# A threshold search beside a split matmul: two low halves between the counts and the decision, units from a table

## The edit

The units of a step (one, two and three times a power of two, as whole numbers, and the power as a float) come from columns of the constant tile, which took the place of a mask that nothing read; `units` no longer computes them, and their memsets are gone. VectorE's low halves of block 0 move: two stand ahead of the search's second decision instead of three, and in every further step both stand between the counts and the decision, where one stood before the decision and one behind it. So each low half that was chunk 2i + 1 ahead of and 2i + 2 behind decision i is now 2i and 2i + 1, both ahead of it. The order of TensorE, ScalarE and GpSimd is the same.

```diff
+    unit = 2 ** (29 - 2 * np.arange(15, dtype=np.int64))
+    c[:, C_UNIT:C_UNIT + 15] = unit
+    whole = (unit[:, None] * np.arange(1, 4)).astype(np.int32).reshape(1, 45)
+    c[:, C_UNIT + 16:C_UNIT + 61] = np.broadcast_to(whole, (P, 45)).copy().view(np.float32)
...
-                    def units():
-                        v.step(dve.tensor_scalar(unitf[:, :], unitf[:, :], 0.25, None, ALU.mult))
-                        v.done(dve.tensor_copy(uniti[:, :], unitf[:, :]))
+                    def units(i):
+                        return const[:, C_UNIT + 16 + 3 * i:C_UNIT + 19 + 3 * i].bitcast(I32)
...
-                        v.step(dve.tensor_scalar(more[:, :], times[:, :], unitf[:, 0:1], 4.0, ALU.mult, ALU.mult))
+                        v.step(dve.tensor_scalar(more[:, :], times[:, :], const[:, C_UNIT + i:C_UNIT + i + 1], 1.0,
+                                                 ALU.mult, ALU.mult))
...
-                    for j in range(3):
-                        v.done(dve.memset(unitf[:, j:j + 1], (j + 1) * 2.0 ** 29))
-                        v.done(dve.memset(uniti[:, j:j + 1], (j + 1) * 2 ** 29))
...
-                    candidates(3, uniti[:, :])
-                    units()
+                    candidates(3, units(0))
                     decide(0)
-                    candidates(3, uniti[:, :])
-                    units()
-                    for n in range(LAG):
-                        low(0, n)
+                    candidates(3, units(1))
+                    low(0, 0)
+                    low(0, 1)
                     for i in range(1, NSTEP):
                         if i > 1:
-                            candidates(3, uniti[:, :])
-                            units()
-                        low(*chunk(0, 2 * i - 2))
+                            candidates(3, units(i))
+                        low(0, 2 * i)
+                        low(0, 2 * i + 1)
                         decide(i)
-                        low(*chunk(0, 2 * i - 1))
                     candidates(1, one[:, :])
-                    low(*chunk(0, 2 * NSTEP - 2))
+                    low(0, 2 * NSTEP)
+                    low(0, 2 * NSTEP + 1)
```

More of the change, by code:

```diff
@@ L33 @@
 LNT = NT // LNCH
-C_ID, C_HM, C_MS, C_MT, C_ONES, C_SAME, C_COL, C_HMT, C_END = 0, 128, 144, 272, 400, 528, 656, 672, 800
+C_ID, C_HM, C_MS, C_UNIT, C_ONES, C_SAME, C_COL, C_HMT, C_END = 0, 128, 144, 272, 400, 528, 656, 672, 800
 QSGN, QKEEP, KSGN, KKEEP, KBIAS, EPSC, ONEC, ZEROC, WSGN, WKEEP, HEADC = range(11)
@@ L46, in constants @@
     c[:, C_MS:C_MS + P] = np.where(p[None, :] > p[:, None], NEG, 0.0)
-    c[:, C_MT:C_MT + P] = np.where(p[:, None] > p[None, :], NEG, 0.0)
     c[:, C_ONES:C_ONES + P] = 1.0
@@ L910, in build @@
             count = sbf("count", [P, 3])
-            unitf = sbf("unitf", [P, 3])
-            uniti = sbf("uniti", [P, 3], I32)
             flip = sbf("flip", [P, 1], I32)
```

## The program it belongs to

```python
# x: (16, 256, 128) normalized; E = 8 experts, H = 512 hidden, CAPACITY = 6
logits = einsum('bld,ed->ble', x, gate_weight)
expert_k = 4 * 128 * CAPACITY                  # 3072
kth_val = sort(logits.reshape(-1))[expert_k - 1]
gates = logits * (logits >= kth_val)
h = gelu(einsum('bld,ehd->bleh', x, w1) + b1, approximate=True)
y = einsum('bleh,edh->blde', h, w2) + b2.T
out = einsum('blde,ble->bld', y, gates)
```

## Where the time went without the edit

| | |
|---|---|
| median of 3 | 1296.11 us |
| profiled execution, its time and its span | 1296.34 us, 1294.6 us |
| TensorE busy (matmuls) | 1078.5 us, 83% |
| VectorE busy | 1066.5 us, 82% |
| ScalarE busy | 811.3 us, 63% |
| GpSimd busy | 224.5 us, 17% |
| granted TensorE clock, mean | 0.941 |
| VectorE, all low halves (256) | 173.3 us, mean 689 ns |
| the first and the last `units` of the search start at | 356.0 and 427.0 us |

### Its profile

How to read it: one execution, slowest core, us unless ns; L and a number is a source line. 1 busy time by engine, 2 the same in 40 slices (tenths; PEclk the granted TensorE clock), 3 DMA queues, 4 the chain that set the end, 5 groups by cost and what they waited for, 6 DMA issues and landing times. The chain is left out here.

```text
span 1294.6 us, 20094 instructions
## 1 busy us (share of the span) xinstructions
PE 1078.5 (83%) x6555; PEld 817.0 (63%) x6555; DVE 1066.5 (82%) x3020; ACT 811.3 (63%) x1525; POOL 224.5 (17%) x549
## 2 busy tenths in 40 slices
PE   2688888887787899999999978969888888457785
PEld 2355555554765677888888854448777777444565
DVE  6589999997476589788777774969999999969996
ACT  3466677765487788999999976745444444226341
POOL 1266666654022000000000000000000000002330
PEclk9999999999589899999999988979999999878897
DMA  3241111100000123111121100000000000000000
GB/s 114 65 166 43 50 50 51 51 26 1 1 1 1 35 84 92 48 49 49 45 64 49 49 9 1 1 1 1 1 1 1 1 1 1 1 18 1 17 23 27
DMA packets 36056, 41.69 MB, mean 32 GB/s; under 512 B 3008, under 2 KB 25264, under 8 KB 35952
## 3 DMA queue, kind: packets, MB, share of 16 engines
q1 hardware_dynamic: 35952, 40.41, 10.2%
HBM read 33.40 MB, written 7.00 MB: 31 GB/s over the span
## 5 line engine op out<-in xcount | busy, mean ns | idle before, releaser
L1207 DVE TENSOR_TENSOR ffn_hl<-ffn_hid,ffn_hh 128x512 fp32r<-128x512 f32 x256 | 173.3, 689 | 85.2 <-ACT ffn_hh L1148 83.1
L1140 ACT ACTIVATE ffn_hid<-bank,ffn_b1T 128x512 f32<-128x512 f32 x256 | 176.1, 688 | 33.6 <-PE bank L1046 26.6
L1730 ACT ACTIVATE delta_kwq<-bank 128x512 f32<-128x512 f32 x192 | 107.1, 604 | 121.1 <-DVE delta_corr L1760 82.1
L2039 POOL TENSOR_TENSOR fp_hid<-fp_silu,fp_up 128x352 f32<-128x352 f32 x32 | 34.4, 1093 | 810.1 <-ACT fp_up L1968 758.0
L1148 ACT ACTIVATE ffn_hh<-ffn_hid 128x512 fp32r<-128x512 f32 x256 | 161.9, 632 | 8.2
L671 ACT ACTIVATE att_prob<-bank 128x384 f32<-128x384 f32 x256 | 111.7, 488 | 82.0 <-PE bank L501 81.9
L766 DVE TENSOR_REDUCE att_mx<-bank 128x3 f32<-128x384 f32 x256 | 129.6, 549 | 5.1 <-PE bank L487 4.3
L1677 PE MATMUL bank<-delta_kq,delta_sel 128*128 128x256 f32 x512 | 116.2, 381 | 0.0
L729 POOL TENSOR_SCALAR_AFFINE_SELECT att_prob<-att_prob 128x256 f32<-128x256 f32 x256 | 100.2, 408 | 89.5 <-ACT att_prob L671 89.5
L1044 PE MATMUL bank<-ffn_xh,ffn_w1h 128*128 128x512 f32 x256 | 106.8, 417 | 0.0
L1677 PEld LDWEIGHTS bank<-delta_kq,delta_sel 128*128 128x128 f32 x512 | 96.2, 190 | 12.5
(11 more groups left out here) (242 smaller groups left out, 2468.2 us busy)
## 6 DMA issues: line engine op xcount, KB each, us to landing
ffnw_w1n<-gates SPq DMA_DIRECT2D x64, 256.0 KB, 3.1
att_stack<-att_halves SPq DMA_DIRECT2D x64, 128.0 KB, 2.7
att_halves<-att_xs SPq DMA_DIRECT2D x16, 256.0 KB, 2.2
x<-in_L_attn_x SPq DMA_DIRECT2D x4, 512.0 KB, 6.2
ffnw_w2n<-in_L_ffn_w SPq DMA_DIRECT2D x1, 2048.0 KB
out_x<-x SPq DMA_DIRECT2D x8, 256.0 KB, 2.2
fp4w<-ffnw_w2n SPq DMA_DIRECT2D x1, 560.0 KB, 3.1
const<-in_const SPq DMA_DIRECT2D x1, 400.0 KB
```

Of the source, the lines that this page charges most:

```text
L1140: act.activation(hid[:, n % 4, :], bank[n % 4][:, :], ACT.Gelu_apprx_tanh, bias=b1T[:, n:n + 1]).then_inc(hid_ready, 1)
L1207: dve.tensor_tensor(hl[:, n % 4, :], hid[:, n % 4, :], hh[:, n % 4, :].bitcast(F32), ALU.subtract).then_inc(hl_ready, 1)
L1730: act.activation(to[:, e:e + 2], bank[RING[m % EARLY]][:, :].rearrange("p (e m b) -> p e m b", e=2, b=B), ACT.Identity).then_inc(spread_in, 1)
```

## A guess before measuring

With the low-half ring broken, ScalarE's and TensorE's work and a two-step ring were to bound the search at 3.9 us a step; 14 steps times 0.98 us gave 13.7 us gained, so 1282.5 us, range 1278.5 to 1288.5.

## Timing with the edit

Run time went down by 0.69%.

The changed kernel takes 1286.24 us, the median of nine executions (1280.3 to 1286.92); the kernel before, beside it, 1293.42 us. The ratio, from the executions and not from the two medians, is 0.9931, 95% interval 0.9908 to 0.9953: some 9 us faster (6 to 12), where 13.6 had been forecast. The medians alone are 7.2 us apart.

A forecast was written before the change was run, and what follows sets the result against it.

The forecast's parts named there:

- the ring through the low half: Block 0 beside the threshold search: low half, counts, total, hidden chunk, low half set each 4.88 us step; the change breaks it.
- The units from the table: VectorE's pair making the units (0.21 and 0.17 us) goes; before it ran into idle time, after it would have counted.
- The new limit: Search step after the change: ScalarE's and TensorE's own work, 3.76 us, taken as 3.9; VectorE some 3.5 with waits.
- the longer ring over two steps: In the search: total, two hidden chunks, GELU, high half, low half, decision, counts; estimated at 7.5 us, near 3.75 a step.
- The sum: Gain over the search: 14 steps times 0.98 us is 13.7 us.
- what follows would neither absorb nor add to the gain: The stretch after the search is full of TensorE work, 72.4 of 75 us, so later blocks leave the gain unchanged.
- The clock: The denser search should keep its granted clock of 0.96.
- The risk named: Two low halves between counts and decision delay the decision; VectorE becomes the ring, 4.9 us a step or more, 1300 us.

## Review

### Why the prediction was right in direction and too large in size

The time fell inside the range given (1278.5 to 1288.5 us) and on the side given; the gain was 8.9 us by the ratio (7.2 between the medians) where 13.6 was forecast. That the time itself came within 3.7 us is in part luck: the forecast took its gain off 1296.11 us, the median of three executions, and over nine the kernel before has 1293.42 us.

**The cause of the gain: the ring through the low half was broken. Right.** Before, each search step lasted 4.88 us because a low half whose input ScalarE had only just made stood ahead of the next candidates on VectorE; so the counts came late, TensorE idled 1.17 us at the total, and the hidden chunk behind it fed that same low half. With the low halves put in their new places and nothing else changed, the step fell to 4.27 us and the kernel took 1282.93 us, against 1283.24 us with the whole change on the same chip and 1291.81 us for the kernel before. So in the times the order is the whole gain; of the 12.6 us by which the search shortened in the traces it brought 10.5.

**The units from the table: hidden before, right; of use afterwards, hardly.** With the table alone the step stayed at 4.88 us and the ratio was 1.0022 (1.0002 to 1.0041); VectorE merely idled 0.2 us longer before its low half. The prediction said that behind the new order the pair of operations that made the units, 0.38 us, would count; it counted 0.16 us a step, since the first of the two sat in a time in which VectorE would have been held up anyway (told next), and from the first candidates to the FP4 layer nothing of that was left (792.9 us with the order alone, 793.6 and 792.2 with both parts).

**The new limit: wrong.** The prediction had ScalarE and TensorE set the new step at 3.76 us and allowed 3.9, with VectorE at some 3.5. VectorE set it, at 4.11 us, the mean of 3.98 and 4.23. The missing 0.6 us and more on VectorE is a collision that the kernel before hardly had: in each step GpSimd subtracts a 128x512 tile for 1.28 us; before, this fell beside the counting operations, which kept their 476 ns (only the multiplication of the units was held, in two steps, to 0.58 us); after, its last 0.8 or 1.1 us fall on the pair of low halves, which takes 1.96 or 2.21 us in place of 1.28. In all twelve steps the pair ends 1.14 to 1.16 us after GpSimd, whether it started 0.2 or 0.5 us behind it. The held low half in turn kept ScalarE's GELU waiting, 4.0 us in six steps, a wait that is gone in the kernel told next. With GpSimd's subtraction cut to 16 of 512 columns, so that the low parts of 13 weight tiles are left out of the result while TensorE's work keeps its size, the pair is left alone: the step is 3.84 us, and VectorE's occupation in a stretch of 43 us falls from 41.45 to 36.23 us while ScalarE's and TensorE's rise to 40.7 and 41.0. There the new step of the forecast, 3.9 us with ScalarE and TensorE as the limit, is met. Whether their own work or the longer ring over two steps, which the prediction put at 7.5 us, sets the 7.7 us that two steps take there, no run separates. The prediction priced VectorE by its busy time before, 48.3 us, and did not ask what would stand beside its operations once they moved.

**The sum.** 14 steps at 0.98 us (4.88 less 3.9) made 13.7. In the traces these 14 steps shortened by 11.7 us: the second by 0.7, the third to the fourteenth by 9.4 together (58.7 less 49.3, so 0.79 each), the fifteenth by 1.6. The part behind them up to the gates gave 0.9, which the sum did not have; the whole search went from 81.4 to 68.8 us, 12.6 us less. The prediction said that what follows would neither absorb nor add to the gain, and there it missed by 1.6 us: from the first candidates to the FP4 layer 11.0 us is left (803.9 less 792.9, means of two traces each). Between gates and FP4 layer the five traces of kernels with the table took 723.2 to 724.8 us and the three without 722.0 to 722.5; why is open. The difference from there to the measured 8.9 us lies within its interval (6 to 12 us): the parts ahead of the search vary by some 6 us from execution to execution.

**The clock: right.** The granted clock of the search did not fall with the denser work, as forecast; it rose: from 360 to 430 us it was 1.00 (the 2.4 GHz level) against 0.96.

**The risk named: not met as put.** The prediction feared that two low halves between counts and decision would delay the decision, to 4.9 us a step and a time of 1300 us. VectorE did become the limit, but at 4.11 us.

### What to carry to other kernels

When operations move on an engine, lay the new order beside what the neighbour engines do at that time, not only beside their waits: a sum of busy times of before prices each operation as it ran in its old company. A wait placed on an engine that holds another up only moves the hold unless the new place is one in which nothing can be held; moving GpSimd out from beside 0.69 us operations made the step 4.40 us instead of 4.11, because an operation of 0.16 us stood in the new place, on the same chain, and was held for 0.9 us. And work that runs in idle time is free to leave in until something else has made that engine full.

### What the runs showed of the hardware

- While GpSimd runs a subtraction with two inputs from SBUF (1.28 us for 128x512), an operation of VectorE with two SBUF inputs isn't over before it, whatever its own size. In twelve steps of the search with the change, the pair of low halves (128x512 each) ended 1.14 to 1.16 us after GpSimd's subtraction, whether it had started 0.2 or 0.5 us after its start. An update of one integer per partition took 0.16 us alone and 1.09 us beside it, ending at 389.93 us where GpSimd ended at 389.91. The same befell an operation with one such input: a multiplication of three floats per partition by a constant, from SBUF to SBUF, took 1.16 us in place of 0.18, ending at 390.70 against 390.67.
- Counting with a comparison and an accumulated sum (one SBUF input of 128x256, 476 ns) isn't held: before, all 46 took 473 to 480 ns, many beside GpSimd.
- The Trainium skill, page "GPSIMD Engine Reference", section "Key points", says that GpSimd shares its SBUF interfaces with VectorE, with contention for operations in a 2-port mode or with two SBUF inputs; the page "Advanced Engine Details and Errata", section "Mode Summary", says that the two "will interfere/block eachother". The traces agree for operations with two SBUF inputs and speak for "block": the key's update lost 0.9 us and ended 0.02 us after GpSimd. For the multiplication with one input, held as well, no run shows in which mode it ran.
- Executions of one kernel differed in when the search began: first candidates at 350.4 to 356.6 us over eight traces. From 320 to 360 us the granted clock was 0.50 to 0.57 where it began late (353.4 us and on) and 0.64 to 0.65 where it began early, the same work on both.
